# Batch order, whole-piece stores, and sums of squares on GpSimd in the preparation of an attention kernel

## The diff under test

Batches are prepared in the order 0, 1. `hi`, `lo` and the staging of v hold two whole pieces, where they held halves of pieces, and are stored a piece at a time. Unit 0 is loaded from its pieces three turns after each was prepared. The input `X` lies where attention's `probs` will lie. Attention waits for K and Q apart. In odd tiles GpSimd sums the squares in four additions of 256, 128, 64 and 32 elements a partition, ahead of its two other operations of the tile; VectorE's reduction is left out there.

```diff
     def batch_of(it):
-        return B - 1 - it // NQT
+        return it // NQT
...
         for it in range(NPIECE):
-            store_v(it, 0)
-            if it > NQT:
-                load(it - 1)
-            store_parts(it, 0)
-            store_v(it, 1)
-            store_parts(it, 1)
-        sp.wait_ge(parts_out[0], NPIECE * 64)
-        sp.wait_ge(v_out[(NPIECE - 1) % 2][0], NPIECE // 2 * 16)
-        load(NPIECE - 1)
+            store_v(it)
+            store_parts(it)
+            if it >= NQT - 1 and it < NPIECE - 1:
+                load(it - NQT + 1)
 
     def gpsimd(pool):
+        def fold_squares(n):
+
+            s, k = n % 2, n // 2
+            sq4 = sq[:, s, :].rearrange("p (g d) -> p g d", d=HD)
+            pool.wait_ge(sq_ready, n + 1)
+            w = HD // 2
+            while w > 1:
+                pool.tensor_tensor(sq4[:, :, 0:w], sq4[:, :, 0:w], sq4[:, :, w:2 * w], ALU.add).then_inc(fold_step, 1)
+                w //= 2
+                pool.wait_ge(fold_step, 3 * k + {4: 1, 2: 2, 1: 3}[w])
+            wait(pool, rms_ready, n - 1)
+            pool.tensor_tensor(ms[:, s, :].unsqueeze(2), sq4[:, :, 0:1], sq4[:, :, 1:2],
+                               ALU.add).then_inc(ms_ready[s], 1)
...
         for n in range(NTILE):
             s = n % 2
+            if s:
+                fold_squares(n)
             pool.wait_ge(rb_ready, n + 1)
...
     def put_hi(act, n):
-        s, it, h = n % 2, n // TG, n % TG // 2
+        s, it, j = n % 2, n // TG, n % TG
         act.wait_ge(tq_ready, n + 1)
-        wait(act, parts_out[h], it * 64)
-        nc.scalar.copy(hi[:, h, :, s * P:(s + 1) * P], p_tq[s]).then_inc(hi_ready, 1)
+        wait(act, parts_out[it % 2], it // 2 * 64)
+        nc.scalar.copy(hi[:, it % 2, :, j * P:(j + 1) * P], p_tq[s]).then_inc(hi_ready, 1)
...
             dve.wait_ge(sq_ready, n + 1)
-            wait(dve, rms_ready, n - 1)
-            nc.vector.tensor_reduce(ms[:, s, :], sq[:, s, :].rearrange("p (g d) -> p g d", d=HD),
-                                    AX.X, ALU.add).then_inc(ms_ready, 1)
+            if not s:
+                wait(dve, rms_ready, n - 1)
+                nc.vector.tensor_reduce(ms[:, s, :], sq[:, s, :].rearrange("p (g d) -> p g d", d=HD),
+                                        AX.X, ALU.add).then_inc(ms_ready[s], 1)
```

More of the change, by code:

```diff
@@ L194, in build @@
         g.passed = top.enter_context(nc.semaphore("passed"))
-        g.kq_in = [top.enter_context(nc.semaphore(f"kq_in{i}")) for i in range(NQT)]
+        g.k_in = [top.enter_context(nc.semaphore(f"k_in{i}")) for i in range(NQT)]
+        g.q_in = [top.enter_context(nc.semaphore(f"q_in{i}")) for i in range(NQT)]
         g.wo_in = top.enter_context(nc.semaphore("wo_in"))
@@ L224, in build @@
         g.staged = work("staged", [P, W_CHUNK])
+        probs_at = work.at
         g.probs = [work(f"probs{i}", [P, 2 * QW]) for i in range(NPB)]
@@ L241, in build @@
         g.xfT = after("xfT", [P, DC, QW])
-        first = prep(nc, g, Arena(nc, weights_at), work_at, Arena(nc, work.at), x, wq, wk, wv, qw, kw, cos, sin,
+        first = prep(nc, g, Arena(nc, weights_at), work_at, Arena(nc, probs_at), Arena(nc, work.at), x, wq, wk, wv, qw, kw, cos, sin,
                      qk_parts, v_all)
@@ L272, in build, with prep @@
         ffn(nc, g, after, Arena(nc, weights_at), wo, wffn, x, qk_parts, v_all, neg_max, attn_t, out)
-def prep(nc, g, low, low_end, high, x, wq, wk, wv, qw, kw, cos, sin, qk_parts, v_all):
+def prep(nc, g, low, low_end, middle, high, x, wq, wk, wv, qw, kw, cos, sin, qk_parts, v_all):
     ident, passed, bank = g.ident, g.passed, g.bank
@@ L282, in sem @@
         return ctx.enter_context(nc.semaphore(name + "_p"))
-    hi = low("hi", [P, 2, 4, 2 * P], F32R)
-    lo = low("lo", [P, 2, 4, 2 * P], F32R)
-    X = low("X", [P, NPIECE * TG, D])
+    hi = low("hi", [P, 2, 4, QW], F32R)
+    lo = low("lo", [P, 2, 4, QW], F32R)
+    X = middle("X", [P, NPIECE * TG, D])
     W = low("W", [P, DC, 3 * D])
@@ L298, in prep @@
     assert low.at <= low_end
-    vst = [high(f"vst{i}", [P, 2, H // QH, 2, QH * STRIP]) for i in range(2)]
+    vst = [high(f"vst{i}", [P, H // QH, TG, QH * STRIP]) for i in range(2)]
     C = high("C", [P, TPB, HD // 2])
@@ L333, in prep @@
     sq_ready = sem("sq_ready")
+    fold_step = sem("fold_step")
     v_ready = sem("v_ready")
-    ms_ready = sem("ms_ready")
+    ms_ready = [sem(f"ms_ready{i}") for i in range(2)]
     rms_ready = sem("rms_ready")
@@ L344, in prep @@
     parts_out = [sem(f"parts_out{i}") for i in range(2)]
-    v_out = [[sem(f"v_out{i}{s}") for s in range(2)] for i in range(2)]
+    v_out = [sem(f"v_out{i}") for i in range(2)]
     g.parts_out, g.v_out = parts_out, v_out
@@ L371, in sync, with store_v @@
             load_x(it)
-        def store_v(it, s):
-            keys = piece_of(it) * KPQ + 2 * s
+        def store_v(it):
+            keys = slice(piece_of(it) * KPQ, (piece_of(it) + 1) * KPQ)
             units = slice(batch_of(it) * H // QH, (batch_of(it) + 1) * H // QH)
[L376 to L379, removed]
@@ L381, in store_parts @@
-        def store_parts(it, s):
-            keys = piece_of(it) * KPQ + 2 * s
-            wait(sp, parts_out[s], it * 64)
+            sp.wait_ge(v_ready, at(it, TG, TG))
+            sp.dma_start(v_all[units].rearrange("u p k e -> p u k e")[:, :, keys],
+                         vst[it % 2][:]).then_inc(v_out[it % 2], 16)
+        def store_parts(it):
             for part, (buf, ready) in enumerate(((hi, hi_ready), (lo, lo_ready))):
-                sp.wait_ge(ready, at(it, TG, 2 * s + 2))
+                sp.wait_ge(ready, at(it, TG, TG))
@@ L386, in store_parts @@
                 for qk in range(2):
                     dst = qk_parts[part, qk, batch_of(it)].rearrange("(c p) t -> p c t", p=P)[
-                        :, :, keys * P:(keys + 2) * P]
-                    sp.dma_start(dst, buf[:, s, 2 * qk:2 * qk + 2, :].bitcast(F32)).then_inc(parts_out[s], 16)
+                        :, :, piece_of(it) * QW:(piece_of(it) + 1) * QW]
+                    sp.dma_start(dst, buf[:, it % 2, 2 * qk:2 * qk + 2, :].bitcast(F32)).then_inc(parts_out[it % 2], 16)
         def load(it):
-            sp.wait_ge(parts_out[1], (it + 1) * 64)
@@ L394, in load @@
-            sp.wait_ge(v_out[it % 2][1], (it // 2 + 1) * 16)
-            load_pair_piece(sp, qk_parts, g.QT, g.KT, 0, piece_of(it), g.kq_in[piece_of(it)])
+            sp.wait_ge(parts_out[it % 2], (it // 2 + 1) * 64)
+            sp.wait_ge(v_out[it % 2], (it // 2 + 1) * 16)
+            load_pair_piece(sp, qk_parts, g.QT, g.KT, 0, piece_of(it), g.q_in[piece_of(it)], g.k_in[piece_of(it)])
             load_v_piece(sp, v_all, g.V, 0, piece_of(it), g.v_in[piece_of(it)])
         for it in range(NPIECE):
-            store_v(it, 0)
@@ L468, in scalar @@
             act.wait_ge(qkv_ready, n + 1)
-            wait(act, ms_ready, n - 1)
+            wait(act, ms_ready[s], n // 2)
             nc.scalar.activation(sq[:, s, :], p_qk[s], ACT.Square).then_inc(sq_ready, 1)
-            wait(act, v_out[it % 2][j // 2], it // 2 * 16)
-            nc.scalar.copy(vst[it % 2][:, j // 2, :, s].rearrange("p u (h e) -> p u h e", e=STRIP)[:, :, :, 0:HD],
+            wait(act, v_out[it % 2], it // 2 * 16)
+            nc.scalar.copy(vst[it % 2][:, :, j].rearrange("p u (h e) -> p u h e", e=STRIP)[:, :, :, 0:HD],
                            p_v[s].rearrange("p (u h e) -> p u h e", h=QH, e=HD)).then_inc(v_ready, 1)
@@ L475, in scalar @@
                 group_std(1)
-            act.wait_ge(ms_ready, n + 1)
+            act.wait_ge(ms_ready[s], n // 2 + 1)
             wait(act, ri_ready, n - 1)
@@ L534, in put_lo @@
         def put_lo(n):
-            s, it, h = n % 2, n // TG, n % TG // 2
+            s, it, j = n % 2, n // TG, n % TG
             dve.wait_ge(hi_ready, n + 1)
-            wait(dve, parts_out[h], it * 64)
-            nc.vector.tensor_tensor(lo[:, h, :, s * P:(s + 1) * P], p_tq[s],
-                                    hi[:, h, :, s * P:(s + 1) * P].bitcast(F32),
+            wait(dve, parts_out[it % 2], it // 2 * 64)
+            nc.vector.tensor_tensor(lo[:, it % 2, :, j * P:(j + 1) * P], p_tq[s],
+                                    hi[:, it % 2, :, j * P:(j + 1) * P].bitcast(F32),
                                     ALU.subtract).then_inc(lo_ready, 1)
@@ L638, in load_quad_piece, with load_pair_piece @@
             sp.dma_start(dst, src).then_inc(landed, 16)
-def load_pair_piece(sp, qk_parts, QT, KT, u, piece, landed):
+def load_pair_piece(sp, qk_parts, QT, KT, u, piece, q_in, k_in):
     b, quad = u // (H // QH), u % (H // QH)
@@ L650, in load_pair_piece @@
                 dst = (QT, KT)[side][row:row + HD, :, piece * QW:(piece + 1) * QW].bitcast(F32)
-                sp.dma_start(dst, src).then_inc(landed, 16)
+                sp.dma_start(dst, src).then_inc((q_in, k_in)[side], 16)
 def load_shift(sp, neg_max, QT, u, piece, landed):
@@ L844, in attention @@
```

(14 more changed lines are left out.)

## The program it belongs to

```python
B, T, D, H, HD = 2, 2048, 256, 16, 16
x = x + layernorm(attention(layernorm(x)))
x = x + layernorm(ffn(layernorm(x)))
# attention: q, k, v = x @ Wq, x @ Wk, x @ Wv, split into 16 heads of 16
q = (q / sqrt(mean(q*q over a head) + eps)) * q_norm_w     # k in the same way
q, k = rope(q), rope(k)
out = softmax(causal(q @ k.T / 4)) @ v
out = out @ Wo
```

## Baseline

| | |
|---|---|
| time, median of 3 runs | 1403.52 us (1402.28 to 1405.36) |
| profiled execution, time | 1402.53 us |
| profiled execution, span | 1400.8 us |
| TensorE (PE) busy in the span | 1326.1 us |
| VectorE (DVE) busy | 753.5 us |
| ScalarE (ACT) busy | 755.2 us |
| GpSimd (POOL) busy | 190.3 us |

### Profiler output for the unedited kernel

The page is one execution under the profiler, slowest core; times in us unless marked ns, Lnnn a source line. Parts: engine busy times, 40 slices in busy tenths (PEclk is TensorE's granted clock), DMA queues, the critical chain, the costliest instruction groups (busy, mean ns, idle before and its releaser), DMA issues. The chain is left out here.

```text
span 1400.8 us, 24995 instructions
## 1 busy us (share of the span) xinstructions
PE 1326.1 (95%) x7554; PEld 829.2 (59%) x7554; DVE 753.5 (54%) x1444; ACT 755.2 (54%) x1021; POOL 190.3 (14%) x364
## 2 busy tenths in 40 slices
PE   6997899999999999999499999999999999999996
PEld 3664233333332333333388888888888888888885
DVE  6995063737373734243673562846628366383623
ACT  4675799999999999999231221312223122221311
POOL 3665022213030312111000000000000000000000
PEclk9998899999999999999699999999999999999998
DMA  6667544434343434230210010100101000010000
GB/s 192 236 212 247 170 118 123 115 120 112 119 117 112 122 107 113 76 96 6 62 52 1 1 46 0 45 0 4 41 0 45 0 15 30 0 45 0 15 1 18
DMA packets 78811, 102.76 MB, mean 73 GB/s; under 512 B 13729, under 2 KB 52513, under 8 KB 77345
## 3 DMA queue, kind: packets, MB, share of 16 engines
q1 hardware_dynamic: 77680, 100.75, 23.9%
q10 hardware_dynamic: 1072, 1.31, 0.3%
HBM read 68.45 MB, written 33.55 MB: 73 GB/s over the span
## 5 line engine op out<-in xcount | busy, mean ns | idle before, releaser
L971 ACT ACTIVATE probs<-psum 128x1024 f32<-128x1024 f32 (+1 forms) x576 | 507.3, 1017 | 26.3 <-PE psum L997 23.6
L1016 PE MATMUL psum<-probs,V 128*32 128x512 f32 (+3 forms) x2560 | 329.6, 547 | 0.0
L997 PEld LDWEIGHTS psum<-QT,KT 64*128 64x128 f32 x1280 | 112.3, 188 | 261.4 <-ACT probs L971 216.4
L997 PE MATMUL psum<-QT,KT 64*128 64x512 f32 (+3 forms) x1280 | 225.2, 424 | 28.1 <-DMA QT<-qk_parts 20.4
L1490 ACT ACTIVATE temp<-psum,S_scales 128x512 f32<-128x512 f32 x128 | 86.6, 688 | 293.5 <-PE psum L1416 293.0
L1416 PE MATMUL psum<-ha_s,Wr 128*128 128x512 f32 x1024 | 240.7, 396 | 0.0
L1416 PE MATMUL psum<-hb_s,Wr 128*128 128x512 f32 x1024 | 240.3, 395 | 0.0
L1416 PEld LDWEIGHTS psum<-ha_s,Wr 128*128 128x128 f32 x1024 | 192.9, 188 | 45.0
L1416 PEld LDWEIGHTS psum<-hb_s,Wr 128*128 128x128 f32 x1024 | 192.0, 188 | 45.2
L946 POOL TENSOR_SCALAR_AFFINE_SELECT probs<-probs 128x256 f32<-128x256 f32 (+1 forms) x288 | 111.4, 406 | 423.4 <-ACT probs L971 420.8
L1060 DVE COPY o_sb<-psum 128x512 f32<-128x512 f32 x32 | 22.0, 688 | 265.0 <-PE psum L1016 265.0
(11 more groups left out here) (86 smaller groups left out, 905.6 us busy)
## 6 DMA issues: line engine op xcount, KB each, us to landing
KT<-qk_parts SPq DMA_DIRECT2D x256, 64.0 KB, 2.3
QT<-qk_parts SPq DMA_DIRECT2D x256, 64.0 KB, 2.3
staged<-wffn SPq DMA_DIRECT2D x11, 1024.0 KB, 5.1
v_all<-vst SPq DMA_DIRECT2D x16, 512.0 KB, 4.0
qk_parts<-hi SPq DMA_DIRECT2D x32, 256.0 KB, 2.5
qk_parts<-lo SPq DMA_DIRECT2D x32, 256.0 KB, 3.1
V<-v_all SPq DMA_DIRECT2D x32, 256.0 KB, 3.0
X<-x SPq DMA_DIRECT2D x8, 512.0 KB, 7.9
```

The source lines that it names most:

```text
L971: nc.scalar.activation(probs[i % NPB][:, 0:n], p_s[i % NSB][:, 0:n], ACT.Exp).then_inc(probs_ready, 1)
L997: ins = pe.matmul(p_s[i % NSB][:, n * QW + c:n * QW + c + w], KT[rows, h // 2, kb * P:(kb + 1) * P], QT[rows, h // 2, qt * QW + q0:qt * QW ...
L1016: ins = pe.matmul(p_o[order % 2][h * STRIP:(h + 1) * STRIP, q0:q0 + w], V[:, kb, h, :], probs[i % NPB][:, n * QW + c:n * QW + c + w], star ...
```

## A guess before measuring

The prediction took TensorE as the preparation's limit before the change, and a two-tile loop through GpSimd and ScalarE after it. 1403.5 - 15 + 32 gave about 1420, lowered to 1418 us, range 1402 to 1430.

## Timing with the edit

The kernel needs nearly the same time, 0.26% less.

The changed kernel took 1399.99 us (median of 20 runs, 1397.29 to 1401.19) against 1403.03 us for the kernel before (20 runs, 1400.40 to 1409.85): a ratio of 0.9974, 95% interval 0.9966 to 0.9983. It is faster by a quarter of a per cent, where 1418 us was forecast. The profiled execution's span is 1397.1 us, against 1400.8 us.

A forecast was written before the change was run, and what follows sets the result against it.

The forecast's parts named there:

- 32 us added: Preparation: the loop through GpSimd's sums loses 2.1 us in each of 15 pairs of tiles, about 32 us.
- something was taken off for a shorter fold: Sum of the forecast: about 1420 us lowered to 1418 us, because the fold may be shorter.
- The loop: Preparation: in-order GpSimd and ScalarE close a loop over two tiles, 8.7 us against 6.6 us for TensorE.
- its two terms, 6.76 and 1.8 us: Loop in preparation: 6.76 us from root to end of second GpSimd operation; 1.8 us for fold with four hand-overs.
- The fold's own time: GpSimd, odd tiles of preparation: four additions take 1.4 us, with four hand-overs about 1.8 us.
- VectorE's saved reduction: Preparation: the 0.69 us saved on VectorE is worth nothing, as VectorE isn't the limit.
- the 15 us of removed waits: Preparation to first attention unit: new batch order and whole pieces in two buffers remove 15 us of gaps.
- the first two terms: Removed waits: 5 us in the preparation and 2 us at the turn to attention.
- the third: Removed waits: 8 us in the first attention unit.
- The strongest rival: Preparation: loop is loose, TensorE stays the limit, removed gaps leave about 1388 us; chance of faster 0.12.

## Looking back

### Why the prediction was wrong

The time fell by only 3.0 us because two large effects nearly cancel. The fold (GpSimd's four additions that sum the squares of an odd tile) cost 28.9 us, and the other parts of the change saved 31.0 us: with the fold taken back and all else of the change kept, the kernel took 1371.10 us, against 1399.99 us for the whole change and 1402.14 us for the kernel before in the same session as this run. (These differ by 2.1 us; the kernel before was 0.9 us slower in the session of the 3.0 us.) The forecast was 15 us removed and 32 us added, 1418 us after something was taken off for a shorter fold.

**The loop was right, and nearly of the size said.** The forecast said that GpSimd's sums, ahead of its two other operations in a list taken in order, and ScalarE, which waits in order for the root, close a loop over two tiles of 8.7 us (its two terms, 6.76 and 1.8 us, add up to 8.56). The trace has 8.46 us. From the root of tile 3 to that of tile 31, 14 pairs, a pair took 8.44 us with the fold and 6.63 us without it, where 6.6 was said: 1.81 us lost a pair, or 27 us in 15 pairs; 2.1 and 32 us were said, and taking the fold out gave 28.9 us. That it is this loop was shown by moving the fold one place ahead in GpSimd's list, with the same work on every engine: the pair took 7.49 us instead of 8.46, and the kernel 1383.35 us instead of 1399.99.

**The fold's own time was nearly right.** 1.8 us was said, 1.95 us measured. The pieces were less so: 0.55 us was said for the addition of 256 elements, and it took 723 ns. From 256 to 128 elements (723 and 452 ns) the time falls by 271 ns, 2.1 ns an element, which leaves an estimated 180 ns beside the elements; the additions of 512, 64 and 32 elements took 1271, 293 and 238 ns, where this line gives about 1265, 315 and 250. The Trainium skill (GPSIMD Engine Reference, Performance versus the Vector engine) gives 4497 ns for an addition of 2048 elements on GpSimd; that is an estimated 2.2 ns an element, and the trace agrees, with its 2.1.

**VectorE's saved reduction was put at nothing, and nothing speaks against it.** It gave up 0.69 us in each odd tile, and was busy 27.85 of 40 us where it had been busy 37.78. In the kernel before, TensorE was busy 39.83 of the 40 us. No run takes the reduction away without the fold, so this isn't shown by itself.

**The step that failed is the 15 us of removed waits: it put the seven attention units after the first at nothing.** It was made of 5 us in the preparation, 2 us at the turn to attention and 8 us in the first unit. Without the fold, the first exponential came 9.0 us earlier (125.94 against 134.92 us in the kernel before), so the first two terms together, 7 us, were fair. So was the third: the first unit became 8.6 us shorter (65.4 against 74.0 us). But the other seven became 13.9 us shorter together, and the forecast has no term for them. It gave no price to K and Q being waited for apart, and looked for removed waits no further than the first unit. In every unit the kernel before waited for a piece's Q as soon as it touched that piece's K, which for three of the four pieces is well before the Q is used. The page of the kernel before had the total, 20.4 us of TensorE's waits for loads of `QT`: one wait in each of the eight units, 5.1 us in the first and 15.3 us in the others. With this one wait split in the kernel before, and nothing else changed, the kernel took 1381.96 us, 20.2 us less, and the seven later units became 13.9 us shorter, as with the whole change.

With 31 in place of 15, and 29 in place of 32, the same sum gives about 1401.5 us. The strongest rival, that the loop would be loose and the kernel about 1388 us fast, was wrong about the loop, and its 15 us of removed waits were wrong by as much as the forecast's.

### What to carry to other kernels

A diff of several parts needs a price for each part: go through the page's idle columns, and for each wait that the diff touches take the total over the whole kernel, not the part of it in the stage where the change seems to act (here 8 us were said for the first unit of attention, and the seven others gained 13.9 us more). Before work is moved to an idle engine, follow the lists of the engines that run in order around one turn: if the moved work stands on a ring of waits, it lengthens every turn, though no engine is full. The place of the work in the list matters beside its length: moving the sums by one place in GpSimd's list was worth 16.6 us here.

### What was unexpected of the hardware

TensorE stood idle for about 1.7 us in every pair of tiles of the kernel after, 12 times between 40 and 140 us, and the granted clock stayed at 1.00, full speed, 2.4 GHz. In the kernel before, TensorE stood idle once for 2.85 us near 110 us, and the next group of matmuls took 3.65 us instead of 1.88, at a granted clock of 0.53, about half speed (1.2 GHz):

```profile
112.15 0.44 PE L574 MATMUL psum<-ident,xn 128*128 128x128 f32 x2 [2.85 <-ACT xn L447]
112.42 3.65 PE L596 MATMUL psum<-W,xnT 128*128 128x512 f32 x4
```

So the many short gaps cost little more than their own length here: 1.81 us was lost a pair.

The repeating gap did not need more room for the next tile to become shorter. The Trainium skill (Perfetto Trace Analysis, Optimization Strategy) says that the same gap repeating on the engine that should be full can mean too few buffers; in this case the order of one engine's list made about half of it, as moving the fold shortened the round from 8.46 to 7.49 us with the buffers unchanged. No run here has more buffers.
